# Stage C of a mixture-of-experts block: GpSimd splits f2 ahead of the next expert's gathers instead of behind them

## The chip, the cores and the metric

The kernel runs on one core of one Trainium2 chip. The metric is device time in microseconds (us). The engines are TensorE (PE, with its weight loads PEld), VectorE (DVE), ScalarE (ACT), GpSimd (POOL) and SyncE (SP, which only issues transfers here); they run apart from one another and meet at semaphores.

## What is computed

An attention layer is followed by eight experts, and each expert takes the 1024 tokens that rank highest for it. Stage C is the last part:

```python
vals, idx = jax.lax.top_k(gate.T, k_cap)            # 8 experts, k_cap = 1024 tokens each
g = _ln(tok[idx_flat], mlp_g, mlp_b).reshape(k_cap, E, d)
y = jnp.einsum('ked,ehd->keh', g, fc1s) + b1s       # 256 -> 1024
y = jax.nn.gelu(y, approximate=True)
y = jnp.einsum('keh,edh->ked', y, fc2s) + b2s       # 1024 -> 256
y = y * w[..., None]
tok = tok.at[idx_flat].add(y.reshape(-1, d))
```

## The kernel before, in words

Stage A computes attention tile by tile and leaves the token rows in DRAM (`tokx` with the gate values beside each row, and `out`). Stage B finds each expert's threshold. Stage C, from about 1245 us on, goes over the experts 0 to 7 (`over_experts`, line 1008): two are written out, four run in a hardware loop of two per turn, two more are written out. An order written by hand sets the work of each engine (`step` in each engine's block), and semaphores tie the engines together.

The products run in a rounded type. So that they come out accurate, each operand is split: a rounded high half (`_hi`, ScalarE or DVE) and the rest, original minus high half (`_lo`). For the weights of expert e ScalarE makes the high halves of f1 and f2 in four pieces each (`split_f1` line 1272, `split_f2` line 1279), and GpSimd makes the low halves in four subtractions each (lines 1056 and 1063; the f2 ones are L1068 and raise `f2_lod`). Both halves of f2 lie in `f2_both`.

One expert on each engine:

- TensorE (`step`, line 1454): fc1 in 16 blocks of 6 matmuls (L1428); after the second block the small matmuls of `lists` for the next expert; then fc2 in 8 blocks of 16 matmuls (L1447, L1450, L1445). The first block of fc2 waits for all four pieces of the f2 split (line 1435). Behind the third and fourth blocks of fc2 stand the transposes of the next expert's token rows (L1413), which wait for the gathers (`got`).
- ScalarE (`step`, line 1302): for each fc1 block a GELU into one of four `y` buffers (L1311) and the high half `y_hi` (L1316); behind each of the first four blocks one piece of f2 (L1285); after the last block four bias operations, then the four pieces of f1 for the next expert (L1277).
- DVE (`step`, line 1239): for each block the low half `y_lo` (L1224), both inputs in SBUF; behind the third block `tokens` for the next expert, which ends with the row numbers `idx` (L1201, `idx_done`); during fc2 the results of each block (L1233, L1236) and the low halves of the next expert's tokens.
- GpSimd (`step`, line 1081): the eight indirect gathers of the next expert's rows (`gather`, L1077), each of which needs `idx`; the four pieces of f2 (L1068); the four pieces of f1 for the next expert (L1060); then the eight scatters that add the results to `out` (L1091). `waited` (L1054) is a tiny operation, "tick", that stands ahead of an indirect transfer and carries the waits. The last expert has no gathers and no f1 split.
- SP (`step`, line 1033): b1 of the next expert; then it waits for the f2 split of this expert and loads the next f2 over it (L1038, 1 MB); then it waits for the next f1 split and loads f1 (L1042).

A GELU may write a `y` buffer only when the `y_lo` of four blocks earlier is done:

```python
act.wait_ge(fc1_full, NB * e + n + 1)
need(act, ylo_done, NB * e + n - 3)
```

The profile prints tiles without their numbers: `f_both`, `f_raw`, `f_hi` and `f_lo` are those of f1 or f2 by their line, `rows` are the gathered token rows.

Of the kernel before, what the change touches and what calls it, by code (L numbers as in the profile page):

```python
# [45 lines left out]
def need(eng, sem, value):  # L46

    if isinstance(value, int) and value <= 0:
        return
    eng.wait_ge(sem, value)  # L50


def dma_count(t, ring, slot, each=16):

    return (t - slot) * (each // ring) + each
# [850 lines left out]
def stage_bc(nc, sb, sem, sems, scope, bank, NT, CAP, SEG, CH, fc1T, b1c, fc2T, b2, ids_sb, tokx,  # L906
# [15 lines left out]
    with scope:  # L922
# [85 lines left out]
        def over_experts(eng, step):  # L1008

            for e in range(2):  # L1010
                step(e, e, 0, True)
            with nc.Fori(1, E // 2 - 1, engines=(eng.engine,), hint_back_edge=True) as j:
                for u in range(2):
                    step(j * 2 + u, u, j, True)
            for e in range(E - 2, E):
                step(e, e % 2, E // 2 - 1, e + 1 < E)

        def all_added(eng, e):

            for s in range(SLOTS):  # L1020
                need(eng, added[s], 16 * (CH // SLOTS) * e)
# [3 lines left out]
        @block.sync  # L1025
        def _(sp):
            sp.dma_start(b1_sb[:, 0, :], b1c[0:P, :]).then_inc(b1_in[0], 16)
            for e in range(E):
                sp.dma_start(b2_sb[:, e * D:(e + 1) * D], b2[e:e + 1, :].broadcast_to((P, D))).then_inc(b2_in, 16)
            sp.dma_start(f1_raw[:], fc1T[0:P, :]).then_inc(f1_in, 16)  # L1030
            sp.dma_start(f2_raw[:], fc2T[0:P, :]).then_inc(f2_in, 16)

            def step(e, r, j, more):
                if more:
                    need(sp, gelu_done, NB * e)
                    sp.dma_start(b1_sb[:, 1 - r, :], b1c[bass.ds((e + 1) * P, P), :]).then_inc(b1_in[1 - r], 16)
                    sp.wait_ge(f2_lod, PIECES * (e + 1))
                    sp.dma_start(f2_raw[:], fc2T[bass.ds((e + 1) * P, P), :]).then_inc(f2_in, 16)  # L1038
                    if isinstance(e, int) and e + 2 >= E:
                        return  # L1040
                    sp.wait_ge(f1_lod, PIECES * (e + 2))
                    sp.dma_start(f1_raw[:], fc1T[bass.ds((e + 2) * P, P), :]).then_inc(f1_in, 16)  # L1042

            sp.wait_ge(f1_lod, PIECES)
            sp.dma_start(f1_raw[:], fc1T[P:2 * P, :]).then_inc(f1_in, 16)
            over_experts(sp, step)
            all_added(sp, E)

        @block.gpsimd
        def _(pool):  # L1050
            def waited(n):

                need(pool, ticked, n)
                nc.gpsimd.tensor_tensor(tick[:], part_id, part_id, ALU.mult).then_inc(ticked, 1)  # L1054

            def split_f1(e):
                for p in range(PIECES):
                    cut = slice(p * PW, (p + 1) * PW)
                    pool.wait_ge(f1_hid, PIECES * e + p + 1)
                    nc.gpsimd.tensor_tensor(f1_lo[:, cut], f1_raw[:, cut], f1_hi[:, cut].bitcast(F32),  # L1060
                                            ALU.subtract).then_inc(f1_lod, 1)

            def split_f2(e):
                for p in range(PIECES):
                    cut = slice(p * PW, (p + 1) * PW)
                    blocks = slice(p * MB // PIECES, (p + 1) * MB // PIECES)
                    pool.wait_ge(f2_hid, PIECES * e + p + 1)
                    nc.gpsimd.tensor_tensor(f2_both[:, blocks, 1, :], f2_raw[:, cut].rearrange("p (m d) -> p m d", d=D),  # L1068
                                            f2_both[:, blocks, 0, :].bitcast(F32), ALU.subtract).then_inc(f2_lod, 1)

            def gather(e, r):
                pool.wait_ge(idx_done, e + 1)
                need(pool, res_done, CH * (e - 1))
                need(pool, grow_full, UNITS * KD * e)
                waited((CH + 1) * e - CH)
                for c in range(CH):
                    nc.gpsimd.indirect_dma_start(  # L1077
                        rows[:, r, c, :], None, tokx, bass.IndirectOffsetOnAxis(ap=idx[:, r, c:c + 1], axis=0)
                    ).then_inc(got[c], 16)

            def step(e, r, j, more):
                if more:
                    gather(e + 1, 1 - r)
                split_f2(e)
                if more:
                    split_f1(e + 1)
                all_added(pool, e)
                for c in range(CH):
                    pool.wait_ge(res_done, CH * e + c + 1)
                    waited((CH + 1) * e + more + 1 + c)  # L1090
                    nc.gpsimd.indirect_dma_start(  # L1091
                        out_rows, bass.IndirectOffsetOnAxis(ap=idx[:, r, c:c + 1], axis=0), res[:, c % SLOTS, :], None,
                        compute_op=ALU.add).then_inc(added[c % SLOTS], 16)

            split_f1(0)
            for r in range(4):
                pool.wait_ge(stored[r], dma_count(NT - 4 + r, 4, r, 32))
            gather(0, 0)
            over_experts(pool, step)

        @block.vector
# [430 lines left out]
```

## Time and profile before

| what | value |
|---|---|
| median of 3 runs | 1681.54 us (1681.41 to 1682.68) |
| the profiled execution | 1679.32 us, of which the span is 1677.5 us |
| mean granted TensorE clock | 0.96 |
| TensorE busy | 1551.2 us, 92% of the span |
| DVE busy | 1310.5 us, 78% |
| ScalarE busy | 1086.2 us, 65% |
| GpSimd busy | 948.7 us, 57% |

The busy shares are averages over stages A, B and C. Matmul records overlap, since the ends of pipelined matmuls are modelled: the distance from one start to the next is the pace, not the length of one record. A row that ends in brackets names the idle time of its engine just ahead of it and what ended that.

### The profile page before, as it was taken

What the parts mean: (1) busy time and instruction counts of PE and PEld (TensorE: products, weight loads), DVE (VectorE), ACT (ScalarE), POOL (GpSimd) and SP (SyncE); (2) the same over time, 40 slices, a digit from 0 to 9 for tenths busy, and PEclk for the clock granted to TensorE, in tenths of its full rate; (3) what the DMA queues carried; (4) which work ended last, traced back from release to release, by engine and by line L of the source; (5) the groups of instructions that cost most, each with busy time, mean ns of one, the idle gap of its engine ahead of it and who ended that gap; (6) DMA issues with size and microseconds to landing.
All of it is one profiled execution on the core that took longest, in us unless ns stands there. A gap on an engine that the chain in (4) does not pass through costs nothing. (4 is left out here: it accounts for less than half of the span.)

```text
span 1677.5 us, 47696 instructions
## 1 busy us (share of the span) xinstructions
PE 1551.2 (92%) x16246; PEld 1319.2 (79%) x16247; DVE 1310.5 (78%) x2920; ACT 1086.2 (65%) x2284; POOL 948.7 (57%) x1585
## 2 busy tenths in 40 slices
PE   4999999999999999999999999996439999999997
PEld 3788888888888888888888888875337787777776
DVE  7988888888888888888888888773866656666553
ACT  3777777767777777777777777673007654576643
POOL 5856565565655656565565655552115756766663
PEclk9999999999999999999999999998559999999999
DMA  4001010010101101011010110000302433332322
GB/s 163 21 11 40 28 39 28 27 40 28 39 28 30 37 28 39 28 33 35 28 39 28 36 31 27 31 24 30 110 20 71 84 75 84 95 92 66 77 51 26
DMA packets 56726, 77.35 MB, mean 46 GB/s; under 512 B 8160, under 2 KB 50272, under 8 KB 54496
## 3 DMA queue, kind: packets, MB, share of 16 engines
q1 hardware_dynamic: 44256, 57.58, 10.6%
q0 software_dynamic: 12288, 17.05, 6.2%
q8 instruction: 150, 2.46, 0.6%
q14 instruction: 32, 0.26, 0.0%
HBM read 49.17 MB, written 25.43 MB: 44 GB/s over the span
## 5 line engine op out<-in xcount | busy, mean ns | idle before, releaser
L339 POOL TENSOR_TENSOR prob<-prob,p_inv 128x512 f32<-128x512 f32 x128 | 135.4, 1059 | 392.1 <-DVE p_inv L497 392.1
L771 PE MATMUL bank<-w_hi,h_hi 128*128 128x512 f32 x768 | 330.4, 430 | 7.4 <-POOL w_lo L299 3.2
L771 PE MATMUL bank<-w_lo,h_hi 128*128 128x512 f32 x768 | 305.7, 398 | 0.0
L771 PE MATMUL bank<-w_hi,h_lo 128*128 128x512 f32 x768 | 305.2, 397 | 0.0
L351 POOL TENSOR_TENSOR raw<-raw,rstd 128x512 f32<-128x512 f32 x256 | 263.7, 1062 | 5.0
L668 ACT COPY pT<-bank 64x256 f32<-64x256 f32 x512 | 188.0, 367 | 48.2 <-PE bank L827 42.0
L1224 DVE TENSOR_TENSOR y_lo<-y,y_hi 128x512 fp32r<-128x512 f32 x128 | 134.8, 1071 | 74.0 <-ACT y_hi L1316 74.0
L649 ACT ACTIVATE sq<-raw 128x512 f32<-128x512 f32 x256 | 160.8, 628 | 42.1 <-DVE ss L468 25.4
L460 DVE COPY raw<-bank 128x512 f32<-128x512 f32 x256 | 175.1, 685 | 14.9 <-PE bank L771 12.8
L771 PEld LDWEIGHTS bank<-w_hi,h_hi 128*128 128x128 f32 x768 | 145.8, 190 | 39.9 <-issue 4.0
L771 PEld LDWEIGHTS bank<-w_hi,h_lo 128*128 128x128 f32 x768 | 145.4, 189 | 34.9
L468 DVE TENSOR_REDUCE ss<-sq 128x8 f32<-128x512 f32 x256 | 166.4, 671 | 0.3 <-ACT sq L649 0.3
L771 PEld LDWEIGHTS bank<-w_lo,h_hi 128*128 128x128 f32 x768 | 146.3, 191 | 21.1
L842 PE MATMUL bank<-wo_hi,o_hi 128*128 128x256 f32 x512 | 152.7, 298 | 10.3 <-ACT g_exp L712 10.3
L842 PE MATMUL bank<-wo_lo,o_hi 128*128 128x256 f32 x512 | 147.3, 288 | 0.0
L842 PE MATMUL bank<-wo_hi,o_lo 128*128 128x256 f32 x512 | 146.9, 287 | 0.0
L1311 ACT ACTIVATE y<-bank,b_sb 128x512 f32<-128x512 f32 x128 | 87.9, 687 | 78.3 <-PE bank L1428 41.8
L827 PE MATMUL bank<-const_sb,raw 128*128 128x128 f32 x1024 | 135.3, 275 | 0.4 <-ACT pT L668 0.3
L612 ACT ACTIVATE ln_junk<-xs,ln_sum 128x256 f32<-128x256 f32 x64 | 32.6, 509 | 159.0 <-DVE ln_sum L400 159.0
L827 PEld LDWEIGHTS bank<-const_sb,raw 128*128 128x128 f32 x1024 | 119.6, 145 | 10.5 <-issue 1.3
L479 DVE TENSOR_REDUCE s_max<-duo 128x8 f32<-128x512 f32 x128 | 87.7, 685 | 37.5 <-PE duo L804 36.7
L1447 PE MATMUL bank<-f_both,y_hi 128*128 128x512 f32 x256 | 99.0, 418 | 18.5 <-POOL f_both L1068 18.5
(166 smaller groups left out, 3976.1 us busy)
## 6 DMA issues: line engine op xcount, KB each, us to landing
tokx<-row SPq DMA_DIRECT2D x64, 132.0 KB, 1.8
xs<-in_x SPq DMA_DIRECT2D x64, 128.0 KB, 2.1
xr<-in_x SPq DMA_DIRECT2D x64, 128.0 KB, 2.2
out_x<-tok SPq DMA_DIRECT2D x64, 128.0 KB, 2.0
f_raw<-in_fc1T SPq DMA_DIRECT2D x8, 1024.0 KB
f_raw<-in_fc2T SPq DMA_DIRECT2D x8, 1024.0 KB, 4.8
raw<-in_wqkvT SPq DMA_DIRECT2D x4, 512.0 KB, 6.0
v_sb<-in_wqkvT SPq DMA_DIRECT2D x2, 512.0 KB, 7.9
```

What stands on the lines that cost most here:

```text
L339: nc.gpsimd.tensor_tensor(part, part, p_inv[:, half, :].unsqueeze(2).broadcast_to((P, HB, SEQ)), ALU.mult).then_inc(prob_done, 1)
L351: nc.gpsimd.tensor_tensor(view, view, scale, ALU.mult).then_inc(qkn_done, 1)
L460: nc.vector.tensor_copy(raw[:, r, b * BANK:(b + 1) * BANK], qkv_bank[b % 3][:]).then_inc(raw_done, 1)
L468: nc.vector.reduce_sum(ss[:, b * HB:(b + 1) * HB], sq[:, b % 2, :].rearrange("p (h d) -> p h d", d=HD), axis=AX.X).then_inc(red_done, 1)
L649: nc.scalar.activation(sq[:, b % 2, :], raw[:, r, b * BANK:(b + 1) * BANK], ACT.Square).then_inc(sq_done, 1)
L668: last = nc.scalar.copy(pT[b * SEQ:(b + 1) * SEQ, half * 4:half * 4 + 4, j, :], src[j * HD:(j + 1) * HD, :, b * SEQ:(b + 1) * SEQ])
L771: last = nc.tensor.matmul(qkv_bank[b % 3][:], hh[:, r, k, :], ww[:, k, cut], start=n == 0, stop=n == 3 * KD - 1)
L827: last = nc.tensor.transpose(tr_bank[k % 2][:, c * P:(c + 1) * P], src[:, c * P:(c + 1) * P], ident)
L842: last = nc.tensor.matmul(op_bank[:, 0:D], oo[:, r, c, :], ww[:, c, :], start=n == 0, stop=n == 3 * PAIRS - 1)
L1224: nc.vector.tensor_tensor(y_lo[:, m, cut], y[:, n % 4, :], y_hi[:, m, cut].bitcast(F32), ALU.subtract).then_inc(ylo_done, 1)
L1311: nc.scalar.activation(y[:, n % 4, :], fc1_bank[n % 2][:], ACT.Gelu_apprx_tanh, bias=b1_sb[:, r, m:m + 1]).then_inc(gelu_done, 1)
L1447: last = nc.tensor.matmul(fc2_bank[c % 2][:], y_hi[:, m, rows_c], both, start=m == 0, stop=m == MB - 1)
```

## The change

In GpSimd's `step` the split of f2 stands ahead of the gathers. Nothing else is touched; all other engines have the same program.

```diff
             def step(e, r, j, more):
+                split_f2(e)
                 if more:
                     gather(e + 1, 1 - r)
-                split_f2(e)
-                if more:
                     split_f1(e + 1)
                 all_added(pool, e)
```

GpSimd inside the hardware loop, first expert of a turn, from the loop's head on, before:

```order
L1054 TENSOR_TENSOR tick<-ids_sb 128x1
L1077 DMA rows<-tokx,idx 128x264 x8
L1067 ISA
L1068 TENSOR_TENSOR f2_both<-f2_raw,f2_both 128x2x256
L1067 REGISTER_ALU
L1068 TENSOR_TENSOR f2_both<-f2_raw,f2_both 128x2x256
L1067 REGISTER_ALU
L1068 TENSOR_TENSOR f2_both<-f2_raw,f2_both 128x2x256
L1067 REGISTER_ALU
L1068 TENSOR_TENSOR f2_both<-f2_raw,f2_both 128x2x256
L1059 REGISTER_ALU
L1060 TENSOR_TENSOR f1_lo<-f1_raw,f1_hi 128x512
```

and now:

```order
L1068 TENSOR_TENSOR f2_both<-f2_raw,f2_both 128x2x256
L1067 REGISTER_ALU
L1068 TENSOR_TENSOR f2_both<-f2_raw,f2_both 128x2x256
L1067 REGISTER_ALU
L1068 TENSOR_TENSOR f2_both<-f2_raw,f2_both 128x2x256
L1067 REGISTER_ALU
L1068 TENSOR_TENSOR f2_both<-f2_raw,f2_both 128x2x256
L1072 REGISTER_ALU
L50 REGISTER_ALU
L50 ISA x2
L1054 TENSOR_TENSOR tick<-ids_sb 128x1
L1077 DMA rows<-tokx,idx 128x264 x8
```

The four subtractions (L1068, each waiting for its piece from ScalarE) have moved past the tick and the eight gathers, and the gathers' waits (L1072, L50: row numbers, results, transposes) now stand behind them.

The same in expert 6, written out behind the loop, before:

```order
L1054 TENSOR_TENSOR tick<-ids_sb 128x1
L1077 DMA rows<-tokx,idx 128x264 x8
L1068 TENSOR_TENSOR f2_both<-f2_raw,f2_both 128x2x256 x4
L1060 TENSOR_TENSOR f1_lo<-f1_raw,f1_hi 128x512 x4
L1054 TENSOR_TENSOR tick<-ids_sb 128x1
```

and now:

```order
L1068 TENSOR_TENSOR f2_both<-f2_raw,f2_both 128x2x256 x4
L1054 TENSOR_TENSOR tick<-ids_sb 128x1
L1077 DMA rows<-tokx,idx 128x264 x8
L1060 TENSOR_TENSOR f1_lo<-f1_raw,f1_hi 128x512 x4
L1054 TENSOR_TENSOR tick<-ids_sb 128x1
```

The subtractions for f1 (L1060) and the scatters behind them keep their place after the gathers.

## Rows read from the trace of the kernel before

**Rows 1.** Chain that ended last, expert 2 (start us, us, engine, tile, line)
```profile
1384.39 0.95 POOL rows L1077
1385.36 5.00 POOL f_both L1068 x4
1390.48 0.79 PE bank L1447
```

**Rows 2.** List of waits (us in total, times, longest us), stages B, C
```profile
PE bank L1447 <- POOL f_both L1068: 18.5, 7, 3.0
```

**Rows 3.** Timeline of TensorE, expert 2 (start us, us, engine, line, operation)
```profile
1387.13 0.39 PE L1428 MATMUL bank<-gT_lo,f_hi 128*128 128x512 f32 x1
1390.48 0.79 PE L1447 MATMUL bank<-f_both,y_hi 128*128 128x512 f32 x1 [2.96 <-POOL f_both L1068]
...
1394.73 0.40 PE L1447 MATMUL duo<-f_both,y_hi 128*128 128x512 f32 x1
...
1397.51 0.39 PE L1447 MATMUL bank<-f_both,y_hi 128*128 128x512 f32 x1
```

**Rows 4.** Windows at fc2's start: length, busy us by engine, PEclk, DMA share, GB/s
```profile
1288.00:1291.60 3.60, 3.57 (x20) 3.16 (x21) 3.42 (x6) 2.94 (x7) 0.00 (x0) 1.00 0.72 239
1338.40:1342.00 3.60, 3.58 (x12) 3.14 (x13) 3.60 (x4) 2.20 (x5) 2.88 (x2) 0.56 0.68 230
...
1544.80:1548.40 3.60, 3.57 (x20) 3.15 (x21) 3.60 (x4) 2.14 (x5) 2.95 (x2) 1.00 0.70 250
1594.90:1598.50 3.60, 3.60 (x12) 3.12 (x13) 3.40 (x4) 2.50 (x6) 2.58 (x2) 0.53 0.68 243
```

**Rows 5.** Timeline of ScalarE, expert 3
```profile
1424.30 0.61 ACT L1285 CAST f_both<-f_raw 128x512 fp32r<-128x512 f32 x1
...
1428.61 0.69 ACT L1311 ACTIVATE y<-bank,b_sb 128x512 f32<-128x512 f32 x1
```

**Rows 6.** Timeline of GpSimd, expert 3
```profile
1418.18 1.57 POOL L1091 DMA_INDIRECT out_x<-res,idx  x1 [0.46 <-issue]
1426.25 0.36 POOL L1054 TENSOR_TENSOR tick<-ids_sb 128x1 f32<-128x1 f32 x1 [6.51 <-DVE idx L1201]
...
1436.34 0.95 POOL L1077 DMA_INDIRECT rows<-tokx,idx  x1 [0.30 <-issue]
1437.31 4.97 POOL L1068 TENSOR_TENSOR f_both<-f_raw,f_both 128x512 fp32r<-128x512 f32 x4
```

**Rows 7.** Timeline of DVE, expert 3
```profile
1425.76 0.16 DVE L1201 TENSOR_TENSOR idx<-lane_n,duo 128x8 int32<-128x8 f32 x1
1425.86 1.29 DVE L1224 TENSOR_TENSOR y_lo<-y,y_hi 128x512 fp32r<-128x512 f32 x2
...
1436.79 10.06 DVE L1224 TENSOR_TENSOR y_lo<-y,y_hi 128x512 fp32r<-128x512 f32 x4 [0.67 <-ACT y_hi L1316]
```

**Rows 8.** The gathers' line, all 64
```profile
DMA to landing us min/median/max: 2.7/2.8/3.2
```

**Rows 9.** Timeline of TensorE, expert 3, transposes for expert 4
```profile
1450.89 1.04 PE L1413 MATMUL bank<-const_sb,rows 128*128 128x128 f32 x8
```

**Rows 10.** Timeline of SP's queue, expert 3
```profile
1442.31 0.33 SPq L1038 DMA_DIRECT2D f_raw<-in_fc2T  x1
```

**Rows 11.** Timeline of GpSimd, expert 0, first and eighth scatter
```profile
1297.51 1.62 POOL L1091 DMA_INDIRECT out_x<-res,idx  x1
...
1313.89 1.55 POOL L1091 DMA_INDIRECT out_x<-res,idx  x1 [0.15 <-POOL tick L1054]
```

**Rows 12.** Timeline of all engines, expert 7
```profile
1625.97 0.69 DVE L1224 TENSOR_TENSOR y_lo<-y,y_hi 128x512 fp32r<-128x512 f32 x1 [4.12 <-ACT y_hi L1316]
...
1626.54 1.27 POOL L1068 TENSOR_TENSOR f_both<-f_raw,f_both 128x512 fp32r<-128x512 f32 x1 [2.71 <-ACT f_both L1285]
...
1627.73 0.69 DVE L1224 TENSOR_TENSOR y_lo<-y,y_hi 128x512 fp32r<-128x512 f32 x1 [1.07 <-ACT y_hi L1316]
```

**Rows 13.** Timeline of TensorE, expert 7
```profile
1625.34 0.62 PE L1428 MATMUL bank<-gT_hi,f_hi 128*128 128x512 f32 x1 [1.80 <-ACT y L1311]
```

## The prediction

> **What bounds the kernel now.** I read the page's first part, where TensorE is by far the busiest engine, then the chain of waits in stage C, then the list of waits, and last the timelines of single engines. A change in stage C is worth something only where TensorE stands still there. The chain shows such a place: GpSimd's gathers, its four subtractions for f2, then the first matmul of fc2 [rows 1]. The list of waits gives its size: 18.5 us in seven waits, the longest 3.0 us [rows 2]. Seven is every expert but the last, which has no gathers to issue. All of this is one execution of 1679.3 us; the median of the three runs shown, 1681.5 us, is 2.2 us above it.
>
> **What the wait costs.** I take expert 2 (of 0 to 7) for its size. The last matmul of its fc1 starts at 1387.13, the first of fc2 at 1390.48; the view counts 2.96 us of that as idle, because it models the matmul as 0.39 us long [rows 3]. In a running stream they start closer: the block of fc2 from 1394.73 to 1397.51 is eight pairs of a 512- and a 256-column matmul in 2.78 us, so the wider takes two thirds of 0.35, or 0.23 us. The true loss is 0.16 us more per wait: 18.5 + 7 x 0.16 = 19.6 us.
>
> The wait has a second price. Expert 2's first block of fc2 runs from 1390.48 to 1394.73, 4.25 us, against the 2.78 us of the second, for the same matmuls [rows 3]. The granted clock says why. In the 3.6 us behind the wait it is 0.56 of 2.4 GHz in expert 1 and 0.53 in expert 6, mostly the 1.2 GHz level; experts 2 and 4 are like these, while experts 0, 3 and 5 have 1.00 (the first and the last of each kind: [rows 4]). TensorE had stood idle for 2.5 to 3 us ahead of each slow stretch. Experts 3 and 5 had the same idle time and kept the clock, so idle time makes the drop possible and does not settle it. The price is 4 x (4.25 - 2.78) = 5.9 us.
>
> **The change part by part.**
>
> *Taken out of fc2's way: the eight gathers.* The split needs only ScalarE's rounded pieces of f2. The last of the four starts at 1424.30 in expert 3 and takes 0.61 us, so it is ready at 1424.91 [rows 5]. GpSimd issues its last scatter of the expert before at 1418.18 and then, but for that scatter's 1.57 us, stands idle (6.51 us) until the row numbers of the next expert let its tick run at 1426.25 [rows 6]. The split goes into that idle time. A piece takes a quarter of 4.97 us, so the last ends at about 1424.9 + 1.4 = 1426.3. Today the split ends at 1442.28 [rows 6], after a wait of 3.0 us, so fc1 ends at about 1439.3. The split is then 13 us early and the whole wait goes, and with the idle time I expect the low clock to go.
>
> *Moved behind the split: the gathers and their tick.* They need the row numbers, which DVE writes at 1425.76 [rows 7]. GpSimd is free at 1426.3 rather than 1426.25, so the eighth gather starts at about 1436.4 rather than 1436.34 [rows 6]. Landing takes 2.7 to 3.2 us [rows 8]: the rows are there by 1439.7. Their reader, TensorE's transposes behind the third block of fc2, ran at 1450.89 [rows 9] and comes 3.1 us earlier, at 1447.8. The margin is 8.1 us and the cost nothing. If that cover were gone, each microsecond would cost 7 us in all.
>
> *Moved with it: a load on SP's queue.* The next f2 load waits for the split and was issued at 1442.31, right behind it [rows 10]. It will go out at about 1426.4, into the gathers. Such a load is seen as 3.6 us at a DMA share of 0.68 to 0.72 and 230 to 250 GB/s [rows 4]; no row shows it beside gathers. Bounds of its cost to them: nothing below, and no gain, since one more transfer on the same engines speeds nothing up; above, every gather waits for the whole 1 MB, 4.4 us. I take nothing for the time, as even 4.4 us lies inside the margin of 8.1 us. The loads of f1 and b1 stay where f1's split puts them.
>
> *GpSimd's later work.* f1's split waits for ScalarE, which starts those pieces after its last GELU, so it keeps its place. The scatters behind it must now keep up with an fc2 that comes 3 to 4.6 us sooner. Expert 0 shows that spacing already: fc2 began at 1288.0 [rows 4], the first scatter started 9.5 us later and the eighth 16.4 us after it [rows 11], 25.9 us into an fc2 of eight times 2.78 us and two sets of transposes. The first piece of f2 comes only after the next expert's first GELU. I count nothing; a split that begins some us late still ends far ahead of fc2.
>
> *DVE beside GpSimd.* Today the split runs beside DVE's last four subtractions for y_lo, which take 10.06 us for four [rows 7], where one alone takes 0.69 us [rows 12]. Now it runs beside the first four. Their order is set by ScalarE: a piece of y_hi, then a piece of f2, so that DVE and GpSimd take turns. The last expert runs just so today: y_lo starts at 1625.97 and 1627.73, GpSimd's first piece at 1626.54, and y_lo takes 0.69 us [rows 12]. So I count nothing, with 10.06 - 4 x 0.69 = 7.3 us per expert as the upper bound. A gain is possible too, as the last four y_lo become short, but nobody waits for these before fc2's fifth block. The Trainium skill, "SBUF — State Buffer", section "Who interferes with whom", says that a DVE instruction with two SBUF inputs and a GpSimd instruction that reads SBUF block one another whole, and the second to issue waits. The 10.06 us agree with it; by the turns of the last expert the sum stays as below, and by the rule with an unlucky order it is that of the third rival.
>
> **Sum.** 19.6 + 5.9 = 25.5 us less. The profiled 1679.3 becomes 1653.8; 2.2 us higher for the median, **1656 us**. Late next is TensorE itself: what else fc2 waits for (the first eight y_lo, the row numbers, the results two blocks back) is there before fc1 ends or within fc2's first blocks.
>
> **The rivals.**
>
> *The clock stays down.* The 19.6 us come, the 5.9 us do not, because other short gaps leave as many slow stretches: 1681.5 - 19.6 = 1662 us. For it: the last expert's fc1 has a gap of 1.80 us behind a late GELU [rows 13], so gaps are left. Against it: all four stretches counted stand directly behind the wait that goes. The reverse is possible as well: if that gap vanished, and with it a slow stretch like expert 2's, another 1.96 + 1.5 us would go, to about 1652 us.
>
> *The transposes wait instead.* The gathers meet the f2 load and land late. At 1 us past the margin in each of seven experts it is 1656 + 7 = 1663 us. Against it stands a margin of 8.1 us over an upper bound of 4.4 us.
>
> *Slower: y_lo holds up fc1.* If the first four y_lo of an expert are blocked as the last four are now, the fourth, which follows the row numbers and starts at 1425.86 [rows 7], ends up to 7.3 us after 1426.55. There are four buffers of y, so the eighth GELU, now at 1428.61 [rows 5], needs it; the slack is 2.06 us. fc1 has two PSUM banks and can run ahead of the GELUs by no more, so the other 5.2 us stand in TensorE's way, 36.7 us in seven experts. Less the 19.6 us won, and with the low clock kept, that is 1681.5 + 17.1 = 1699 us. It decides from about 2.06 + 25.5 / 7 = 5.7 us extra per expert on, a mean y_lo of 2.1 us. For it: 10.06 us for four today. Against it: the last expert's 0.69 us.
>
> *It does not do what it says.* Were the split still late, because scatters run into it, nothing would change: 1681.5 us. They would have to end some 10 us later than the rows say.
>
> **Chances.** The forecast 0.72, the clock 0.15, the transposes 0.05, y_lo 0.05, no effect 0.03. A measurement of this kernel can tell about 0.2%, 3.4 us, from no change; so faster 0.92 (the first three), same 0.03, slower 0.05. The range goes down past 1652 for the last expert's gap and up past 1663 for the clock and the transposes, with the 1.3 us by which the runs shown differ and some us for waits that I have not seen: 1650 to 1667 us.
>
> **What would show it.** Right: no fc2 matmul that waits for f2's split; first blocks of fc2 of about 2.8 us; granted clock 1.00 at the turns from fc1 to fc2; GpSimd's four pieces early in each fc1, with y_lo at 0.69 us in all sixteen blocks; the f2 load issued some 13 us ahead of fc2. Wrong: y_lo above 1 us in the first four blocks, a longer fc1, or transposes that wait for gathers. The forecast fails if TensorE's idle time turns up at another line, or if the clock is low in as much of stage C as before.

## The result and the profile after

The changed kernel takes 1653.29 us (median of 4 runs, 1651.17 to 1654.69) against 1682.11 us (4 runs, 1681.41 to 1682.82): a ratio of 0.9828 with an interval of 0.9811 to 0.9845, or 28.8 us less (26.1 to 31.8). The forecast was 1656 us, in a range of 1650 to 1667 us, and 25.5 us less; the time lies in the range, the 25.5 us lie just outside the interval of the gain.

The line of the f2 subtractions shows the main step [rows 2]. In the changed kernel (lines behind the change stand one lower) GpSimd waits for ScalarE's pieces, and under "who waited for it" nothing stands any more:

```profile
L1068 POOL TENSOR_TENSOR f_both<-f_raw,f_both x32: 1274/1292/1454, 1263.5 to 1603.9; 128x512 fp32r<-128x512 f32 x32
its engine sat idle before it (us, times) until:
  ACT f_both L1284: 20.5, 28
who waited for it (us, times):
```

TensorE at the turn from fc1 to fc2 of expert 3, in the timeline, which answers to [rows 3]:

```profile
1426.27 0.39 PE L1427 MATMUL bank<-gT_lo,f_hi 128*128 128x512 f32 x1
1426.49 0.39 PE L1446 MATMUL bank<-f_both,y_hi 128*128 128x512 f32 x1
...
1429.31 0.40 PE L1446 MATMUL duo<-f_both,y_hi 128*128 128x512 f32 x1
...
1432.08 0.39 PE L1446 MATMUL bank<-f_both,y_hi 128*128 128x512 f32 x1
```

From the last matmul of fc1 to the first of fc2 it is 0.22 us, no gap is left; the first block takes 2.82 us, the second 2.77 us. The windows at the start of fc2 (columns as in [rows 4]) in experts 0 and 6 have the full clock, and so have the other five:

```profile
1284.60:1288.20 3.60, 3.60 (x22) 3.15 (x21) 1.94 (x4) 3.55 (x9) 0.00 (x0) 1.00 0.01 2
...
1568.50:1572.10 3.60, 3.60 (x23) 3.15 (x22) 1.98 (x4) 3.55 (x9) 0.00 (x0) 1.00 0.02 5
```

GpSimd in expert 3's time, which answers to [rows 6]: last scatter, first and last piece, tick, last gather.

```profile
1405.39 1.57 POOL L1090 DMA_INDIRECT out_x<-res,idx  x1 [0.46 <-issue]
1406.93 1.34 POOL L1068 TENSOR_TENSOR f_both<-f_raw,f_both 128x512 fp32r<-128x512 f32 x1
...
1412.20 1.29 POOL L1068 TENSOR_TENSOR f_both<-f_raw,f_both 128x512 fp32r<-128x512 f32 x1 [0.47 <-ACT f_both L1284]
1413.46 0.63 POOL L1054 TENSOR_TENSOR tick<-ids_sb 128x1 f32<-128x1 f32 x1
...
1423.53 0.95 POOL L1077 DMA_INDIRECT rows<-tokx,idx  x1 [0.30 <-issue]
```

The split follows the last scatter at once and ends at 1413.5, 13 us ahead of fc2. DVE next to it, which answers to [rows 7]:

```profile
1408.11 0.72 DVE L1223 TENSOR_TENSOR y_lo<-y,y_hi 128x512 fp32r<-128x512 f32 x1 [1.07 <-ACT y_hi L1315]
...
1412.97 0.16 DVE L1200 TENSOR_TENSOR idx<-lane_n,duo 128x8 int32<-128x8 f32 x1
1413.08 2.26 DVE L1223 TENSOR_TENSOR y_lo<-y,y_hi 128x512 fp32r<-128x512 f32 x3
```

The line of y_lo shows that none of the 128 takes longer than 0.97 us and that no engine waits for one:

```profile
L1223 DVE TENSOR_TENSOR y_lo<-y,y_hi x128: 678/693/972, 1262.9 to 1619.7; 128x512 fp32r<-128x512 f32 x128
```

The row numbers come at 1412.97 and the tick 0.49 us behind them, the same distance as before: the gathers lost nothing. The f2 load goes out right behind the split, into the gathers, and the longest landing of a gather has grown from 3.2 us [rows 8] to 4.9 us (SP's queue, then the gathers' line):

```profile
1413.51 0.33 SPq L1038 DMA_DIRECT2D f_raw<-in_fc2T  x1
```

```profile
DMA to landing us min/median/max: 2.7/2.8/4.9
```

### The profile page after: what moved, and what is told of

Same layout as the page of the kernel before. It is cut to its first block and busy times, and to the rows that moved or that the text cites. A ratio compares the mean times of both kernels' runs of the same rounds, so it can differ in the third digit from the quotient of the medians.

```text
span 1649.4 us, 47696 instructions
## 1 busy us (share of the span) xinstructions
PE 1542.3 (94%) x16246; PEld 1312.6 (80%) x16247; DVE 1278.8 (78%) x2920; ACT 1085.3 (66%) x2284; POOL 941.9 (57%) x1585
## 3 DMA queue, kind: packets, MB, share of 16 engines
q1 hardware_dynamic: 44256, 57.58, 10.8%
## 5 line engine op out<-in xcount | busy, mean ns | idle before, releaser
L842 PE MATMUL bank<-wo_hi,o_hi 128*128 128x256 f32 x512 | 152.8, 298 | 10.3 <-ACT g_exp L712 10.3
L1223 DVE TENSOR_TENSOR y_lo<-y,y_hi 128x512 fp32r<-128x512 f32 x128 | 90.0, 708 | 86.6 <-ACT y_hi L1315 86.5
L1090 POOL DMA_INDIRECT out_x<-res,idx x64 | 102.5, 1602 | 14.3 <-issue 9.3
```

What stands on the lines that cost most here:

```text
L842: last = nc.tensor.matmul(op_bank[:, 0:D], oo[:, r, c, :], ww[:, c, :], start=n == 0, stop=n == 3 * PAIRS - 1)
L1090: nc.gpsimd.indirect_dma_start(out_rows, bass.IndirectOffsetOnAxis(ap=idx[:, r, c:c + 1], axis=0), res[:, c % SLOTS, :], None, compute_op= ...
```

## Experiments

Stage C is taken here from the first matmul of fc1 (expert 0) to the end of the span. The ratios are those to the kernel before on the same chip.

| run | median us | ratio, interval | span | fc1 begins | stage C |
|---|---|---|---|---|---|
| before | 1682.11 | | 1677.5 | 1259.4 | 418.1 |
| the change | 1653.29 | 0.9828 (0.9811 to 0.9845) | 1649.4 | 1257.3 | 392.1 |
| changed_again | 1653.91 | 0.9828 (0.9809 to 0.9846) | 1655.4 | 1263.5 | 391.9 |
| two_behind | 1657.97 | 0.9863 (0.9845 to 0.9881) | 1654.7 | 1258.9 | 395.8 |
| three_behind | 1666.55 | 0.9912 (0.9896 to 0.9928) | 1664.3 | 1260.7 | 403.6 |
| f2_load_late | 1655.63 | 0.9839 (0.9821 to 0.9858) | 1654.3 | 1262.2 | 392.1 |
| gathers_at_11 | 1654.77 | 0.9829 (0.9812 to 0.9846) | 1654.9 | 1262.9 | 392.0 |
| gathers_at_16 | 1696.56 | 1.0084 (1.0068 to 1.0099) | 1695.3 | 1260.0 | 435.3 |
| split_twice | 1662.86 | 0.9883 (0.9864 to 0.9902) | 1661.0 | 1262.1 | 398.9 |
| split_at_once | 1657.94 | 0.9848 (0.9834 to 0.9861) | 1656.8 | 1262.7 | 394.1 |
| dve_rounds_f2 | 1652.86 | 0.9813 (0.9795 to 0.9832) | 1651.7 | 1263.2 | 388.5 |
| dve_from_second | 1646.74 | 0.9790 (0.9777 to 0.9803) | 1644.9 | 1260.4 | 384.5 |

**How much the wait costs, piece by piece.** Two of the four pieces go behind the gathers:

```diff
-                split_f2(e)
+                split_f2(e, range(2) if more else range(PIECES))
                 if more:
                     gather(e + 1, 1 - r)
+                    split_f2(e, range(2, PIECES))
                     split_f1(e + 1)
```

> Two of the four f2 pieces stay ahead of the gathers, two go behind them. My theory (fc2's wait is the last piece's end less the end of fc1): in expert 3 of the changed kernel the row numbers come at 1412.97, the gathers then take 11.06 us as before, two pieces 2.55 us, so the split ends at about 1426.9 and fc2, free at 1426.49 there, starts at about 1427.05: a wait of 0.6 us in seven experts, 4 us, so about 1657 us, and the clock stays up as the gap is short. Rival (the gain is that the last four y_lo no longer stand beside a subtraction of GpSimd): half of that is back, so about half of the 28.8 us is lost, 1668 us. Rival (the gathers' place itself matters): as the changed kernel, 1653 us.

Measured: 1657.97 us, stage C 3.7 us longer than with the whole split ahead. In three_behind the two `2`s are `1`:

> One of the four f2 pieces stays ahead of the gathers, three go behind them. My theory: the split ends one piece later than with two behind, at about 1428.2 in expert 3's time, and the wait is 1.9 us in seven experts, 13 us; 1666 us if the clock stays up, up to 1676 us if each wait also brings a slow first block of fc2 (1.4 us each). Rival (contention of y_lo): three quarters of 28.8 us lost, 1675 us, with the loss in y_lo rather than in TensorE's wait for the split.

Measured: 1666.55 us, stage C 11.5 us longer. The waits' lists have the loss at the place that the theory names, first two behind, then three, but in six experts and not in seven: expert 0, whose fc1 takes some 4 us more than that of the next, has no such wait.

```profile
PE bank L1447 <- POOL f_both L1068: 2.6, 6, 0.5
```

```profile
PE bank L1447 <- POOL f_both L1068: 9.8, 6, 1.7
```

With 0.16 us more per wait, as in the prediction, these are 3.6 and 10.8 us. With all four behind it was 18.5 us [rows 2]. So the loss begins where the split ends after fc1 and then grows with the pieces; y_lo's contention would have taken half and three quarters of the gain. The clock is full behind the waits of 1.7 us (three_behind, from the start of fc2 in expert 2; expert 5 is like it):

```profile
1386.60:1390.20 3.60, 3.60 (x21) 3.16 (x22) 2.63 (x5) 3.29 (x8) 1.80 (x2) 1.00 0.67 237
```

The price of the clock is thus no fixed share of the wait: ahead of fc2 it came only with waits of 2.5 to 3 us, and only with some of these. In fc1 it also came with a shorter one, 1.80 us in expert 7 of the kernel before [rows 13] (granted clock 0.53 in the 3.6 us from 1625.4 on).

**Where profiles differ beyond that.** The changed kernel once more, unchanged:

> The changed kernel as it is, beside the others of this group. Stage C, from the first matmul of fc1 to the end, 392 us as in its first profile, whatever the total is; the total 1653 us within 3 us. My theory says that the few us by which profiles differ beyond that arise ahead of stage C, where nothing was changed; the rival is that stage C itself varies (by its clock).

Stage C takes 391.9 us after 392.1 us, while the span is 6.0 us longer. The difference is there when fc1 begins (the first lines of fc1 in the timelines of the change and of this run):

```profile
1257.26 0.77 PE L1427 MATMUL bank<-gT_hi,f_hi 128*128 128x512 f32 x1 [1.29 <-DVE gT_lo L1214]
```

```profile
1263.46 0.77 PE L1427 MATMUL bank<-gT_hi,f_hi 128*128 128x512 f32 x1 [1.30 <-DVE gT_lo L1214]
```

Over all twelve profiles it begins between 1257.3 and 1263.5 us, though nothing ahead of it that matters for stages A and B was changed. What varies there stays open.

**The load among the gathers.** SP holds the f2 load back until the first block of fc2 is done:

```diff
                     sp.wait_ge(f2_lod, PIECES * (e + 1))
+                    sp.wait_ge(fc2_full, CH * e + 1)
```

> As the changed kernel, but SP holds the f2 load until the first block of fc2 is done, so that it no longer meets the gathers. My theory: the gathers' longest landing goes back from 4.9 us to about 3.2 us, and the time stays at 1653 us, since the landings have margin. Rival (the load is costly among the gathers, or useful early): 2 us or more to either side, one way if the gathers wait for it, the other if ScalarE's pieces of f2 now wait for the load.

The longest landing goes back to 3.2 us, and stage C stays at 392.1 us: the collision exists and costs nothing. (The gathers' line of this run:)

```profile
DMA to landing us min/median/max: 2.7/2.8/3.2
```

**The gathers' margin.** GpSimd holds the gathers until y of the eleventh block is rounded; in the second run the 11 is 16:

```diff
                 if more:
+                    pool.wait_ge(yhi_done, NB * e + 11)
                     gather(e + 1, 1 - r)
```

> As the changed kernel, but GpSimd starts the gathers only when ScalarE has rounded y of the eleventh block, about 8.1 us later (1421.6 instead of 1413.5 in expert 3's time). My theory (the gathers have margin, since each half of the transposes needs only its own four): the last four land at about 1434.5 to 1436.5, the second transposes read them at 1438.56, and the time stays at 1653 us. Rival (the margin of 8.1 us that I worked out is all there is, and the f2 load takes the rest): transposes wait 1 to 2 us in seven experts, 1660 to 1667 us.

> The same with the gathers held until y of the last block is rounded, about 15 us later. My theory: the fourth gather lands at about 1436.2 and the eighth at 1441.3 in expert 3's time, against transposes at 1434.9 and 1438.56, so TensorE waits 1.3 and 1.4 us in seven experts, about 20 us: 1673 us; more, up to 1695 us, if the scatters, which then also run late, push the f2 split into a run without gaps that blocks y_lo. Rival (gathers have no part in the time at all): 1653 us.

Eight microseconds cost nothing: 392.0 us in stage C. In expert 3 the eighth gather of gathers_at_11 starts at 1436.80, and its readers, the second transposes, at 1444.13:

```profile
1436.80 0.95 POOL L1077 DMA_INDIRECT rows<-tokx,idx  x1 [0.30 <-issue]
```

```profile
1444.13 1.03 PE L1413 MATMUL bank<-const_sb,rows 128*128 128x128 f32 x8
```

Held to the last block, the gathers cost 43 us and make the kernel slower than before, a little over the upper end that was expected. Some 28 us of that lie in fc2 of experts 0 to 6 (28.1 us each on average instead of 24.1) and 15 us in fc1 of experts 1 to 6 (25.7 instead of 23.2). The waits' list of gathers_at_16 has three parts: TensorE for the gathers (10.3 of the 24.0 us belong to the wait ahead of the first fc1, which every version has), for the results, and, in fc1, for GELUs that wait for y_lo (14.7 us, where the same list of the changed kernel has 3.2 us):

```profile
PE bank L1413 <- DMA rows<-tokx,idx: 24.0, 15, 10.3
...
PE bank L1428 <- ACT y L1311: 14.7, 14, 2.0
...
ACT y L1311 <- DVE y_lo L1224: 11.1, 8, 1.5
...
PE duo L1447 <- DVE res L1236: 7.6, 7, 1.1
```

The late scatters push the split into one run (in expert 3 four subtractions in 5.61 us behind the scatter of 1426.97), and in experts 1 to 6 a y_lo is held for 6.5 to 6.6 us. That is the third rival's mechanism, brought on by late scatters.

**DVE beside GpSimd.** Each piece is followed by another subtraction of the same size into a spare tile that nobody reads:

```diff
                                             f2_both[:, blocks, 0, :].bitcast(F32), ALU.subtract).then_inc(f2_lod, 1)
+                    need(pool, spared, PIECES * e + p)
+                    nc.gpsimd.tensor_tensor(spare[:], b2_sb[:, cut], b2_sb[:, cut], ALU.subtract).then_inc(spared, 1)
```

> Behind each f2 piece GpSimd does one more subtraction of the same size, which reads SBUF and writes a spare tile; nobody reads that. The pieces are then back to back for some 11 us instead of taking turns with DVE. My theory (DVE and GpSimd block one another, and in the changed kernel only their turns save y_lo): y_lo of the second to fourth block take about 2.5 us each, the fourth ends at about 1418.1 in expert 3's time, the eighth GELU comes some 2.3 us late, and seven experts lose about 16 us, 1669 us; the gathers start 4.4 us later, inside their margin. Rival (the contention only costs where y_lo is at the end of fc1, or DVE has room for it): y_lo is longer but the time stays at 1653 to 1655 us.

Measured: 6.8 us longer in stage C, not 16 us, and not spread over the experts: experts 1 to 5 lose nothing (fc1 takes 23.1 to 23.2 us there as in the changed kernel), expert 0 loses 2.3 us and expert 6 loses 4.9 us. No y_lo of experts 1 to 5 takes longer than 1.8 us. In expert 6 two y_lo take 9.12 us; the line of y_lo says that one of them took 8.52 us, and that GELUs waited for it:

```profile
1557.15 9.12 DVE L1228 TENSOR_TENSOR y_lo<-y,y_hi 128x512 fp32r<-128x512 f32 x2 [1.07 <-ACT y_hi L1320]
```

```profile
L1228 DVE TENSOR_TENSOR y_lo<-y,y_hi x128: 675/692/8520, 1267.8 to 1631.6; 128x512 fp32r<-128x512 f32 x128
...
who waited for it (us, times):
  ACT y L1315: 4.7, 2
```

TensorE then stands still for 3.07 us, and the clock falls behind that (its timeline, then the window):

```profile
1566.51 0.56 PE L1432 MATMUL bank<-gT_hi,f_hi 128*128 128x512 f32 x1 [3.07 <-ACT y L1315]
```

```profile
1566.70:1570.30 3.60, 3.60 (x10) 2.79 (x10) 3.47 (x20) 2.28 (x4) 1.12 (x2) 0.53 0.43 182
```

So the third rival's mechanism is real and cost 4.9 us in this one expert, the clock's share included. My 2.5 us for each y_lo was wrong all the same, which asked for a run in which the same work as in the changed kernel stands without gaps: GpSimd waits once, for all four pieces.

```diff
             def split_f2(e):
+                pool.wait_ge(f2_hid, PIECES * (e + 1))
                 for p in range(PIECES):
...
-                    pool.wait_ge(f2_hid, PIECES * e + p + 1)
```

> The changed kernel with the same work in the same order, but GpSimd waits for all four rounded pieces of f2 before its first subtraction, so that the four run without a gap and do not take turns with DVE. My theory (a run without gaps keeps a y_lo out until its end, and turns are what makes the new place free): the run goes from about 1412.1 to 1417.3 in expert 3's time, the fourth y_lo ends at 1418 instead of 1413.8, the eighth GELU needs it at 1415.8, and seven experts lose 2.2 us each, 15 us: 1669 us. Rival (DVE has room enough wherever the split stands in the first half of fc1): 1654 us.

The theory fell: stage C is 2.0 us longer, and all of the loss is in expert 0, 2.3 us (there fc1 waits 1.87 us for the late low halves of the tokens; the 2.3 us of split_twice have a wait of 1.84 us at the same place). The experts 1 to 6 lose nothing. The four subtractions take 6.38 us instead of some 5, and the y_lo beside them 1.8 us at most, so in this run the two engines take turns by themselves (GpSimd in expert 3, then the line of y_lo):

```profile
1419.95 6.38 POOL L1068 TENSOR_TENSOR f_both<-f_raw,f_both 128x512 fp32r<-128x512 f32 x4 [5.26 <-ACT f_both L1284]
```

```profile
L1223 DVE TENSOR_TENSOR y_lo<-y,y_hi x128: 671/693/1786, 1268.4 to 1627.3; 128x512 fp32r<-128x512 f32 x128
```

**What bounds fc1 now.** ScalarE needs longer for each of the first four blocks than TensorE (1.76 us from one GELU to the next against 1.36 us for six matmuls), as it also rounds a piece of f2. DVE takes these pieces over, with the same waits; the lines that go are ScalarE's, those that come are DVE's, behind `low_y` and `tokens`:

```diff
-                    if n < PIECES:
-                        split_f2(e, n)
...
+                    if n in (0, 1, 3, 4):
+                        split_f2(e, (0, 1, 3, 4).index(n))
```

> DVE instead of ScalarE makes the rounded pieces of f2, behind y_lo of the first, second, fourth and fifth block. My theory of what bounds fc1 now (ScalarE, which needs 1.76 us for each of the first four blocks where TensorE needs 1.36 us): fc1 gets 0.5 to 0.7 us shorter in each expert, 4 to 5 us in all, 1648 us. Rival (DVE's new copies and its y_lo meet GpSimd's subtractions and wait): DVE falls behind by more than it has room for, the GELUs wait for y_lo, and the time is 1655 us or more.

Stage C is 3.6 us shorter, but the total is the same within its interval: fc1 of experts 1 to 6 goes to 22.5 or 22.6 us from 23.1 to 23.2 us, that of expert 7 to 23.4 us from 25.6 us, and expert 0 loses 2.8 us. There the low halves of its second half of the tokens come late (TensorE's timeline), and behind that wait the granted clock is 0.53 for 3.6 us:

```profile
1280.40 0.47 PE L1427 MATMUL bank<-gT_hi,f_hi 128*128 128x512 f32 x1 [2.27 <-DVE gT_lo L1214]
```

With ScalarE as before for expert 0 and DVE for all others:

```diff
-                    if n < PIECES:
+                    if n < PIECES and isinstance(e, int) and e == 0:
                         split_f2(e, n)
...
+                    if n in (0, 1, 3, 4) and not (isinstance(e, int) and e == 0):
+                        split_f2(e, (0, 1, 3, 4).index(n))
```

> DVE makes the rounded pieces of f2 as in dve_rounds_f2, but only from the second expert on; in the first, where dve_rounds_f2 lengthened fc1 by 2.8 us, ScalarE makes them as before. My theory: fc1 is 22.5 us in the six experts in between (23.15 before), the first keeps its 27.3 us, the last comes to about 23.4 us from 25.5 us: about 6 us below the changed kernel, 1648 us. Rival (the shorter fc1 brings the scatters or the gathers into the way): no better than dve_rounds_f2, 1653 us.

1646.74 us, 7.6 us below the changed kernel in stage C: 3.8 us in fc1 of experts 1 to 6 and 3.7 us in that of expert 7, which takes 21.9 us. With 0.9790 (0.9777 to 0.9803) to the change's 0.9828 (0.9811 to 0.9845) this is the fastest version here, faster than the kernel before and the changed one. fc1's line in the changed kernel and in this one shows what went, the waits for GELUs (the view adds up the idle time of the matmuls and of the weight loads, so its fall is not the gain):

```profile
its engine sat idle before it (us, times) until:
  ACT y L1310: 15.2, 21
```

```profile
its engine sat idle before it (us, times) until:
  ACT y L1321: 4.2, 7
```

## Why the prediction came out as it did

- **The wait, 19.6 us.** Right. It is gone in all seven experts: fc1, up to the first matmul of fc2, is 19.5 us shorter in these seven together. two_behind and three_behind bring the wait back in the sizes that follow from the times of the pieces.
- **The clock, 5.9 us.** Right in place and nearly in size: all seven starts of fc2 have the full clock, and fc2 of these seven is 6.4 us shorter together, 6.2 us of it in experts 1, 2, 4 and 6. (The prediction took expert 2's block of 4.25 us for all four; those of experts 1 and 6 took 4.4 us.) Idle time and clock together come to 418.1 - 392.1 = 26.0 us in stage C, against 25.5 us.
- **What lies beyond.** The two profiles differ by 28.1 us, and 2.1 us of that are there before fc1 begins, where the change does nothing. The median's 28.8 us were not split up in this way; that its excess over 26 us also comes from ahead of stage C is what changed_again suggests (stage C the same within 0.2 us, the span 6 us longer) and is not shown for every run.
- **Gathers behind the split, nothing.** Right in the sum, but the margin, a step of the working, was mis-sized. I set the eighth gather against the first transposes and got 8.1 us. The first transposes need only the first four gathers, and the second come 3.66 us later (1438.56 against 1434.90), so after 8 us of delay some 4 us were still left.
- **The load among the gathers, nothing.** Right: at most 1.7 us more for the slowest landing, less than the 4.4 us that bounded it.
- **y_lo beside GpSimd, nothing.** Right in the sum: the longest y_lo of the changed kernel takes 0.97 us. The step that failed is the reason and the price behind it, so that the nothing came out partly by luck. I took 10.06 us for four as a slowdown of each and credited ScalarE's turns with the rescue. In fact one y_lo was held for 6.05 us, the others of that stretch took 1.78 us beside f1's split or 0.69 us. Without ScalarE's turns y_lo took up to 1.8 us and experts 1 to 6 still lost nothing (split_at_once); what did cost was one y_lo held to the end of a run (split_twice, expert 6). What decides whether one is held stays open.
- **The clock rival's gap in expert 7** stayed, with 1.91 us for 1.80 us [rows 13], and did not spread. The slow stretch behind it went in the changed kernel, yet fc1 of that expert kept its length (25.59 and 25.57 us), so that stretch had cost next to nothing. The reverse of that rival, 1652 us, comes near the measured time, but the gap that it wanted gone stayed.

## What to carry to other kernels

An engine that works for a late reader and an early one should do the early reader's work as soon as its input is there, if it stands idle at that time: here the order on GpSimd cost seven waits though GpSimd was busy 57% of the time. Take the wait's start-to-start distance rather than the idle time of the view, and look at the clock behind it, which here made the price a third higher. Set each moved transfer against the reader of that very transfer, not against the first reader of the group.

## What the runs showed of the hardware

When several GpSimd subtractions ran without gaps, a y_lo that by the profile had begun 0.1 to 0.5 us ahead of one of them was in some cases held until the end of the run. The time grows with the subtractions that follow it: 3.6 us with two pieces behind the gathers, 4.8 us with three, 6.05 us with four. In split_twice it was 8.52 us: there y_lo began 1.18 us after the first of eight, 0.07 us ahead of the second, and was held through the other seven. The lines of y_lo are those of two_behind and three_behind, then the one of before in expert 3, which began at 1436.79, 0.5 us ahead of GpSimd's 1437.31 [rows 6, 7]:

```profile
L1224 DVE TENSOR_TENSOR y_lo<-y,y_hi x128: 676/692/3614, 1264.5 to 1625.2; 128x512 fp32r<-128x512 f32 x128
```

```profile
L1224 DVE TENSOR_TENSOR y_lo<-y,y_hi x128: 676/692/4829, 1266.4 to 1634.9; 128x512 fp32r<-128x512 f32 x128
```

```profile
L1224 DVE TENSOR_TENSOR y_lo<-y,y_hi x1: 6051/6051/6051, 1436.8 to 1436.8; 128x512 fp32r<-128x512 f32 x1
```

Other y_lo that began inside such a run took turns with it at 1.8 us (split_at_once), and GpSimd's subtractions then came 1.7 us apart. What makes one y_lo wait for the end and another take turns is not shown, nor is a start just ahead enough: in before, expert 3, one began 0.26 us ahead of f1's four subtractions and took 0.68 us. The Trainium skill, "SBUF — State Buffer", section "Who interferes with whom", says of DVE and GpSimd: "Issue order, not op shape, decides who blocks." That one blocks the other agrees with the 6.05 us; by their start times in the profile, though, the held y_lo was ahead of the run and lost. Which of the two wins is not settled by these runs, and whether the recorded start is the moment of issue isn't either.
